# A graph block on one core: VectorE takes a row when GpSimd has finished the seventh gather behind it, not the second

### Which function is being tuned?

```python
h = relu(layernorm(x))
# layer 0: maximum over the edges that end in a node
feat = concatenate([h[dst], h[src] - h[dst]], axis=-1)
x = x + relu(segment_max(feat @ W.T + b, dst))
h = relu(layernorm(x))
# layer 1: sum of the edges' attributes, then three dense layers
agg = segment_sum(edge_attr, dst)            # edge_attr: (106250, 128)
m = relu(concatenate([h, agg, u[batch]], axis=1) @ W1 + b1)
x = x + relu(m @ W2 + b2) @ W3 + b3
```

### What does the change do?

The wait on `gather_issued` asks for a higher count. For row j of a slot it was for gathers 0 to j+2 of that slot on (the row's own and two behind it); it is now for the row's own and seven behind it. It still stands only in loops 1 to 24 (`picks`), and not for the row that TensorE picks.

```diff
+BEHIND = 7
...
                         dve.wait_ge(gathered[s][j], i * 16 + 16)
                         if picks(i):
-                            dve.wait_ge(gather_issued, gathers_before(i, s) + j + 3)
+                            dve.wait_ge(gather_issued, gathers_before(i, s) + j + 1 + BEHIND)
                     beside(i, s, q, j)
```

### What does the profiler show before the change?

One profiled execution on the slowest core, in us unless ns is written; L12 is line 12 of the kernel. 1 busy time (PEld: TensorE's weight loads), 2 busy tenths in 40 slices (PEclk: granted clock), 3 DMA queues, 4 the chain that ended last, 5 costly groups with the idle time before them and its releaser, 6 DMA issues.

```text
span 1131.5 us, 20720 instructions
## 1 busy us (share of the span) xinstructions
PE 853.0 (75%) x4990; PEld 509.3 (45%) x4990; DVE 832.7 (74%) x2874; ACT 719.0 (64%) x1082; POOL 833.3 (74%) x835
## 2 busy tenths in 40 slices
PE   6237778878887887878878788788778887861588
PEld 6234445444454444545544444354444454431355
DVE  7796677777776877787767777777687677776675
ACT  4258567666775775777766757767676577610375
POOL 5577777777777777777777777777777777775772
PEclk9669999998998998999889989999899899975699
DMA  8865777787778778877877778778777787774353
GB/s 214 217 178 182 208 227 221 226 229 228 219 222 232 222 217 228 236 227 219 232 230 226 213 218 232 214 215 231 228 230 206 211 246 224 213 234 154 96 149 101
DMA packets 87037, 239.09 MB, mean 211 GB/s; under 512 B 20084, under 2 KB 46172, under 8 KB 73757
## 3 DMA queue, kind: packets, MB, share of 16 engines
q1 hardware_dynamic: 60028, 181.51, 51.6%
q0 software_dynamic: 26768, 56.54, 21.1%
q10 hardware_dynamic: 144, 0.13, 0.0%
HBM read 122.44 MB, written 115.68 MB: 210 GB/s over the span
## 4 chain that ended last, share of the span: by engine, by line
POOL 71%; issue 22%; PE 4%; DMA 2%; DVE 1%; ACT 0%; POOLq 0%; DVEq 0%; ACTq 0%
POOL ring L536 68%; POOL ring L566 3%; PE pM L757 1%; PE pT L748 1%; PE pO L899 0%; DMA ring<-run_rows,end_i 0%; PE pM L877 0%; PE pH L887 0%; PE pM L878 0%; DMA X<-x_dram 0%; DMA B_rows<-AB 0%; DVE stats L947 0%; DMA ring<-B_rows,src_t 0%; DMA run_rows<-fix,fix_i 0%; PE pM L859 0%
## 5 line engine op out<-in xcount | busy, mean ns | idle before, releaser
L536 POOL DMA_INDIRECT ring<-B_rows,src_t x760 | 768.6, 1011 | 240.8 <-issue 231.3
L817 PE MATMUL pM<-edges,AB 128*128 128x384 bf16 x2352 | 616.0, 346 | 0.0
L817 PE MATMUL pM<-edges,tiles 128*128 128x384 bf16 x1176 | 410.9, 349 | 176.3 <-DVE edges L1059 169.9
L1059 DVE TENSOR_SCALAR edges<-pT,tiles 128x384 bf16<-128x384 bf16 x504 | 206.3, 409 | 164.9 <-DMA ring<-B_rows,src_t 158.0
L817 PEld LDWEIGHTS pM<-edges,AB 128*128 128x128 bf16 x2352 | 243.9, 104 | 154.4 <-issue 37.9
L1141 DVE SCALAR_TENSOR_TENSOR ring<-ring,keep 128x128 f32<-128x128 f32 x832 | 285.2, 343 | 0.0
L647 ACT ACTIVATE edges<-edges,ones 128x1536 bf16<-128x1536 bf16 x168 | 264.7, 1576 | 5.5
L817 PEld LDWEIGHTS pM<-edges,tiles 128*128 128x128 bf16 x1176 | 122.1, 104 | 322.0 <-DVE edges L1059 246.5
L1129 DVE SCALAR_TENSOR_TENSOR ring<-ring,drop 128x128 f32<-128x128 f32 x760 | 259.2, 341 | 9.8 <-DMA ring<-B_rows,src_t 5.7
L644 ACT ACTIVATE edges<-names_more,tiles 128x384 bf16<-128x384 f32 x336 | 178.9, 604 | 91.4 <-PE pM L817 84.4
L644 ACT ACTIVATE edges<-w_both,tiles 128x384 bf16<-128x384 f32 x336 | 178.7, 603 | 73.6 <-PE pM L817 69.4
(11 more groups left out here) (148 smaller groups left out, 377.3 us busy)
## 6 DMA issues: line engine op xcount, KB each, us to landing
run_rows<-ring SPq DMA_DIRECT2D x103, 1024.0 KB, 5.1
ring<-edge_attr_dram SPq DMA_DIRECT2D x104, 448.0 KB
ring<-B_rows,src_t POOLq DMA_INDIRECT x760, 3.0
ring<-edge_attr_dram SPq DMA_DIRECT2D x104, 60.0 KB
X<-x_dram SPq DMA_DIRECT2D x6, 448.0 KB, 6.6
B_rows<-AB SPq DMA_DIRECT2D x6, 448.0 KB, 3.1
names_more<-pe_names SPq DMA_DIRECT2D x12, 192.0 KB
fix<-pe_keys SPq DMA_DIRECT2D x24, 96.0 KB
```

The costliest lines, as they stand in the source:

```text
L536: pool.indirect_dma_start(gat[:, s, j, :], None, B_rows, bass.IndirectOffsetOnAxis(ap=src_t[:, k0 + j:k0 + j + 1], axis=0), engine_sem=gat ...
L817: mm = pe.matmul(pGT[q], B_parts[part][:, t, :], hot, start=(t == 0 and part == 0), stop=(t == NT - 1 and part == 2))
L1059: dve.tensor_scalar(oh_dve_at(q * (used + 1) + m), keys[q], node_key[:, t:t + 1], None, ALU.is_equal).then_inc(oh_dve_ready, 1)
```

### How long did it take before?

| | |
|---|---|
| time, median of 3 runs | 1131.96 us |
| the profiled execution: its time, its span | 1133.19 us, 1131.5 us |
| busy: GpSimd (POOL), VectorE (DVE) | 833.3 us (74%), 832.7 us (74%) |
| busy: TensorE (PE), ScalarE (ACT) | 853.0 us (75%), 719.0 us (64%) |
| mean granted TensorE clock | 0.897 |
| chain that ended last | POOL 71%, issue 22%, PE 4%, DMA 2%, DVE 1% |
| of it, gathers of `B_rows` (L536) | 68% of the span |
| VectorE's running maximum L1129, running sum L1141, mean of one | 341 ns, 343 ns |
| `low_bits` L1068, `high_bits` L1075, mean of one | 418 ns, 351 ns |
| a gather, from issue to landing, median | 3.0 us |
| last gather's landing begins; VectorE's last running maximum starts | 1034.24 us; 1037.08 us |

### What was predicted before the run?

The prediction took GpSimd's 760 gathers to bound the loops. Its one gain was 7 us, a sixth of 40 us lost in long gathers, with no cost at the end: 1125 us, range 1110 to 1138.

### Did it help?

New time over old: 0.9719, so faster.

The kernel after takes 1101.33 us, the median of 4 runs (1101.15 to 1101.52); the kernel before, run beside it, 1132.39 us. The ratio is 0.9719 with a 95% interval of 0.9695 to 0.9742: 31 us faster. The profiled execution has a span of 1099.8 us against 1131.5 us.

A forecast was written before the change was run, and what follows sets the result against it.

The forecast's parts named there:

- What bounds the kernel: In the loops: GpSimd's 760 gathers, 768.6 us busy, were said to be the bound, hardly ever waiting for VectorE.
- The way of the gain: VectorE's rows would start at a gather's end instead of at a landing, and this phase might shorten gathers.
- If the new phase spares a sixth of that, the gain is 7 us: In the loops: gathers of 1.003 us against 0.95 us lose 40 us over 760; a sixth spared gives 7 us.
- The holder: Within a gather: one that held the two-byte operation high_bits took 1.40 us, 0.45 us more than one without.
- The picture of the kernel before: Before the one-hots: a landing lets VectorE go; in one such row it started 0.46 us after a gather's end.
- No cost at the end: Last loop, without the wait: 6.5 us of added lag costs nothing, as 32 rows give back up to 13 us.
- The way to a slower kernel: Two-byte operations meeting each gather's start add 12 ns to each of 760, 9 us, or 1141 us; slower 0.26.

### Why was the prediction wrong?

The forecast was 1125 us, with a range of 1110 to 1138 us, and faster as the likeliest side. The side was right, the size was not: 1101 us, 31 us less than before, where 7 us had been forecast.

- **What bounds the kernel: right.** GpSimd's gathers bound the loops and VectorE does not hold them up. GpSimd's idle time was 240.8 us before and after, and the 31.6 us by which the 760 gathers' busy time fell (768.6 to 737.0 us) are the 31.7 us of the span.
- **The way of the gain: right in outline.** VectorE is now let go by the end of a gather instead of by a landing, and this shortens gathers. A kernel with an even longer lag, in which a row waited for the landing of the row five further on instead, took 1128.3 us.
- **"If the new phase spares a sixth of that, the gain is 7 us": this is the step that failed.** The sixth rested on no row. Of the 40 us that the loops were said to lose in long gathers, 7 us were to be spared. The time above 0.945 us was 50.4 us over all gathers, and 31.6 us of it went away, over three fifths. The trace of before had what was needed to size it: between 150 and 1000 us nearly the whole excess, 37.6 us, lay in the 240 of 650 gathers with a row step (running maximum or sum) started back to back within the last 0.18 us before the gather or at its start, and the other 410 had 0.6 us. With the seventh gather behind, 80 such gathers with 11.1 us were left.
- **The holder was misread.** The prediction blamed the two-byte operations, since one of them, `high_bits`, ran within a gather of 1.40 us. In the gathers of 1.40 us it was a running maximum begun hundredths of a microsecond before the gather's start, with the running sum behind it; the two-byte operation only came next. With the two-byte operations moved behind both row steps, about half way into the gather, the kernel took 1100.6 us, as fast as with them in front.
- **The picture of the kernel before was too regular.** One row that started 0.46 us behind a gather's end was taken for the usual one. The 158.0 us of idle time before the one-hots came in only 91 waits, 1.7 us each, for 504 one-hots: late landings stopped VectorE, and it then ran rows of 0.85 us back to back across the starts of gathers. Most rows of before were let go by nothing: VectorE was behind and catching up, its running maximum 5.2 us or more after the start of its own gather and 7.4 us in the median, in loops 2 to 24.
- **No cost at the end: right.** From the start of the last gather (1034.2 us in the kernel before) to the end of the span it was 1131.5 - 1034.2 = 97.3 us before and 1099.8 - 1003.0 = 96.8 us after. Even with the twelfth gather behind, the kernel took 1100.95 us.
- **The way to a slower kernel did not come.** It had two-byte operations hold gathers by meeting their start. They did meet it (in 568 of 760 gathers one was going 0.10 us after the start), and those gathers had no excess.

The main cause: in the kernel before, VectorE's row steps, run back to back after late landings, were going when gathers started and held them, by 37.6 us between 150 and 1000 us. A wait far enough behind to cover nearly all late landings makes VectorE start most rows right behind the end of a gather, with the steps out of the way of the next start; 11.1 us of holds are left there. GpSimd's gathers, which bound the kernel, became 31.6 us shorter in all, and the span 31.7 us. The wait must reach beyond the lag that VectorE has anyway: with the third gather behind the kernel took 1130.2 us, with the fifth 1101.3 us, with the twelfth 1101.0 us. The traces point to both inputs in SBUF as what lets a row step hold a gather: the same running maximum with one input in PSUM was back to back around the start of 30 gathers, over eight traces, and held none; no run changed the inputs' place alone. What stays open is what makes some landings late, where between the third and the fifth the step lies, and why a step that is let go by the end of a gather does not hold the next one though it starts 0.07 us ahead of it.

### What carries over to other kernels?

When two engines get in each other's way for a moment per instruction, look at the distribution of the slower one's durations and not its mean: find which operation of the other engine was going at the start of each long one, and check it against the short ones, since what overlaps the middle of a long instruction may only be what comes next. Where the engine with slack is the one in the way, tie it to the beat of the engine that bounds the kernel, with a count of that engine's own instructions. Measure the lag that it has already, and choose a count that comes later than that and later than nearly every data arrival. Here a sweep of the count showed a step and not a slope, and beyond the step a longer lag, up to twelve of 32 rows, cost nothing.

### What was not expected of the hardware?

- Running maximum and sum, of 0.34 us each, made a gather of 0.945 us take up to 1.40 us where the two ran back to back across its start. The same maximum with one of its inputs in PSUM delayed none.
- The other way round the cost is small: a running maximum that started 0.07 to 0.08 us ahead of a gather, after an idle time, took 0.40 us instead of 0.34 us, and the gather was not held.
- Rows of 64 KB gathered by GpSimd landed 2.4 to 7.8 us after the gather's start in the kernel before, 3.0 us in the median of the 134 whose landing the trace tells, and 54 of these took over 4.7 us. The late ones, and not the median, set how the whole loop ran.
